# Expert weights in transfers of 1 MB, the input pack in two pieces, fewer products of zeros: an eight-core gated cross-attention kernel

### Which function is being tuned?

```python
# x (8, 128, 256), ctx (8, 128, 256); layernorm without gain, eps 1e-5
x = x + tanh(g_xattn[0]) * attention(layernorm(x), ctx, mask)          # softmax over masked keys
x = x + tanh(g_ffn[0])   * moe0(layernorm(x))   # 8 experts, 256 -> 1024 -> 256, gelu, top 2, biases
x = x + tanh(g_xattn[1]) * sigmoid_attention(layernorm(x), ctx)        # ctx @ sigmoid(x^T ctx / sqrt(128))
x = x + tanh(g_ffn[1])   * moe1(layernorm(x))   # 64 experts, 256 -> 176 -> 256, silu, top 6, and a shared
                                                # gated expert: silu(g) * u, width 352
```

### What was edited?

The down weights of unit v and the up weights of unit v+1 come in one transfer of 1 MB, into 12 slots for such pairs; the first up matrix has a transfer of its own. The pack comes in two transfers, and the router weights of layer 1 in a third behind the pairs of layer 0. The softmax's sum is taken by VectorE from the finished exponentials, and the exponential goes ahead of the centred context on ScalarE. The read of the first attention, the correction of x, the turning and the copying go in halves. The products of zeros behind the first seven are gone. Between the layers, the second half of the gathering product goes behind the products that spread the mean.

```diff
-UP_SLOTS, DOWN_SLOTS, SPLIT_SLOTS, HID_SLOTS = 14, 10, 6, 3
+PAIR_SLOTS, SPLIT_SLOTS, HID_SLOTS = 12, 6, 3
...
-WARM_START, WARM_SCORE0, WARM_SOFTMAX0, WARM_NORM1, WARM_NORM2 = 7, 2, 5, 0, 2
...
+        def up_of(v):
+            return weights_sb[:, (v - 1) % PAIR_SLOTS, 0:UP].rearrange("p (k f) -> p k f", k=KD)
+
+        def down_of(v):
+            return weights_sb[:, v % PAIR_SLOTS, UP:UP + DOWN]
+
...
-            def load_up(v):
-                if v >= UP_SLOTS:
-                    sp.wait_ge(up_done, ups_through(v - UP_SLOTS))
-                sp.dma_start(up_sb[:, v % UP_SLOTS].rearrange("p k f -> p (k f)"), w_up[v]
-                             ).then_inc(up_in[v % UP_SLOTS], 16)
-
-            def load_down(v):
-                if v >= DOWN_SLOTS:
-                    sp.wait_ge(w_lo, v - DOWN_SLOTS + 1)
-                sp.dma_start(down_sb[:, v % DOWN_SLOTS], w_down[v]).then_inc(down_in[v % DOWN_SLOTS], 16)
+            def load_pair(v):
+
+                if v >= PAIR_SLOTS - 1:
+                    sp.wait_ge(up_done, ups_through(v - PAIR_SLOTS + 1))
+                if v >= PAIR_SLOTS:
+                    sp.wait_ge(w_lo, v - PAIR_SLOTS + 1)
+                if v < UNITS - 1:
+                    sp.dma_start(weights_sb[:, v % PAIR_SLOTS], w_pairs[v]).then_inc(pair_in[v % PAIR_SLOTS], 16)
+                else:
+                    sp.dma_start(down_of(v), w_last).then_inc(pair_in[v % PAIR_SLOTS], 16)
 
             sp.dma_start(packed[:, X_T:CTX_T], pack[:, X_T:CTX_T]).then_inc(first_in, 16)
-            sp.dma_start(packed[:, X:CTX], pack[:, X:CTX]).then_inc(second_in, 16)
-            sp.dma_start(packed[:, CTX:PACK], pack[:, CTX:PACK]).then_inc(third_in, 16)
-
-            load_up(0)
+            sp.dma_start(packed[:, CTX_T:GATE1], pack[:, CTX_T:GATE1]).then_inc(second_in, 16)
+            sp.dma_start(up_of(0).rearrange("p k f -> p (k f)"), w_first).then_inc(first_up_in, 16)
             for v in range(FIRST1):
-                if v + 1 < FIRST1:
-                    load_up(v + 1)
-                load_down(v)
+                load_pair(v)
+            sp.dma_start(packed[:, GATE1:PACK], pack[:, GATE1:PACK]).then_inc(gate1_in, 16)
             sp.dma_start(sh_up_sb[:].rearrange("p k f -> p (k f)"), w_sh_up).then_inc(sh_up_in, 16)
             sp.dma_start(sh_down_sb[:], w_sh_down).then_inc(sh_down_in, 16)
             for v in range(FIRST1, UNITS):
-                load_up(v)
-                load_down(v)
+                load_pair(v)
             sp.wait_ge(x_final, 1)
             sp.dma_start(out, xs).then_inc(stored, 16)
             sp.wait_ge(stored, 16)
@@ -275,12 +277,17 @@
             def up(v):
                 task = ups_through(v) - 1
...
-                pe.wait_ge(up_in[v % UP_SLOTS], 16 * (v // UP_SLOTS + 1))
+                if v == 0:
+                    pe.wait_ge(first_up_in, 16)
+                else:
+                    pe.wait_ge(pair_in[(v - 1) % PAIR_SLOTS], 16 * ((v - 1) // PAIR_SLOTS + 1))
                 for c in range(CHUNKS):
                     for k in range(KD):
+                        if v == 0 and c == 0:
+                            pe.wait_ge(x_kept, k + 1)
                         if v == 1 and c == 0:
                             first_use(0, k)
-                        m = nc.tensor.matmul(dst[:, c * S:(c + 1) * S], up_sb[:, v % UP_SLOTS, k, c * P:(c + 1) * P],
+                        m = nc.tensor.matmul(dst[:, c * S:(c + 1) * S], up_of(v)[:, k, c * P:(c + 1) * P],
...
+            def gather_turned(k):
+
+                for h in range(KD):
+                    m = nc.tensor.matmul(ps_up[0][:, h * S:(h + 1) * S], score1[:, k, h * P:(h + 1) * P],
+                                         ctx_tg[:, k, :], start=False, stop=k == KD - 1 and h == KD - 1)
+                return m
...
             for k in range(KD):
                 m = nc.tensor.matmul(ps_a[:, 0:S], mean_of[:], x_in_t[:, k, :], start=k == 0, stop=k == KD - 1)
             m.then_inc(mean_done, 1)
-            keep_warm(WARM_SCORE0)
-            pe.wait_ge(ctx_t_in, 16)
+            pe.wait_ge(second_in, 16)
             pe.wait_ge(xc_ready, 1)
             for k in range(KD):
                 m = nc.tensor.matmul(ps_o[0][:, 0:S], xc_t[:, k, :], ctx_t[:, k, :], start=k == 0, stop=k == KD - 1)
@@ -360,21 +373,17 @@
             for k in range(KD):
                 m = nc.tensor.matmul(ps_m[:, 0:1], ctx_t[:, k, :], mean_of[:, 0:1], start=k == 0, stop=k == KD - 1)
             m.then_inc(ctx_mean_done, 1)
-            keep_warm(WARM_SOFTMAX0)
             pe.wait_ge(probs_ready, 1)
             nc.tensor.transpose(ps_b[:, 0:S], probs[:], ident[:]).then_inc(probs_turned, 1)
-            pe.wait_ge(third_in, 16)
             pe.wait_ge(probs_t_ready, 1)
             pe.wait_ge(ctx_c_ready, 1)
-            nc.tensor.matmul(ps_o[1][:, 0:D], probs_t[:], ctx_c[:], start=True, stop=True).then_inc(read0_done, 1)
+            for k in range(KD):
+                nc.tensor.matmul((ps_o[1], ps_a)[k][:, 0:P], probs_t[:], ctx_c[:, k * P:(k + 1) * P], start=True,
+                                 stop=True).then_inc(read0_done, 1)
             nc.tensor.matmul(ps_m[:, 0:D], probs_t[:], ctx_sb, start=True, stop=True).then_inc(read0_plain, 1)
-            keep_warm(WARM_NORM1)
-            pe.wait_ge(x_ready, 1)
-            for k in range(KD):
-                m = nc.tensor.transpose(ps_up[0][:, k * S:(k + 1) * S], xn[:, k * P:(k + 1) * P], ident[:])
-            m.then_inc(x_turned, 1)
-
-            pe.wait_ge(x_kept, 1)
+            for k in range(KD):
+                pe.wait_ge(x_ready, k + 1)
+                nc.tensor.transpose(ps_up[k][:, 0:S], xn[:, k * P:(k + 1) * P], ident[:]).then_inc(x_turned, 1)
             up(0)
             up(1)
...
-            keep_warm(WARM_NORM2)
             for k in range(KD):
                 pe.wait_ge(xn_ready[k], 1)
                 nc.tensor.matmul(ps_turn[k][:, 0:D], xn[:, k * P:(k + 1) * P], ctx_sb, start=True, stop=True
                                  ).then_inc(score1_done, 1)
             pe.wait_ge(ctx_tg_ready, 1)
-            for k in range(KD):
-                pe.wait_ge(score1_ready, k + 1)
-                for h in range(KD):
-                    m = nc.tensor.matmul(ps_up[0][:, h * S:(h + 1) * S], score1[:, k, h * P:(h + 1) * P],
-                                         ctx_tg[:, k, :], start=False, stop=k == KD - 1 and h == KD - 1)
-            m.then_inc(x_turned, 1)
-            pe.wait_ge(sums_ready, KD)
-            for k in range(KD):
+            pe.wait_ge(score1_ready, 1)
+            gather_turned(0)
+            for k in range(KD):
+                pe.wait_ge(sums_ready, k + 1)
                 m = nc.tensor.matmul(ps_o[0][:, 0:S], score_sum[:, k:k + 1].broadcast_to([P, P]),
                                      ctx_tg_mean[:, k, :], start=False, stop=k == KD - 1)
             m.then_inc(mean_spread, 1)
+            pe.wait_ge(score1_ready, KD)
+            gather_turned(1).then_inc(x_turned, 1)
             for k in range(KD):
                 m = nc.tensor.matmul(ps_m[:, 0:D], ctx_tg[:, k, :], score1[:, k, :], start=False, stop=k == KD - 1)
             m.then_inc(read1_done, 1)
             pe.wait_ge(xc_ready, 2)
+            pe.wait_ge(gate1_in, 16)
             gate(1)
...
                 nc.scalar.activation(act_sb[:, at % 2, 0:chunks, :].rearrange("p c s -> p (c s)"), src, ACT.Silu
                                      ).then_inc(act_done, 1)
 
-            act.dma_start(packed[:, CTX_T:X], pack[:, CTX_T:X]).then_inc(ctx_t_in, 16)
             act.dma_start(b2_sb[:], b2).then_inc(b2_in, 16)
             nc.scalar.preload_act_table(ACT.Exp)
-            act.wait_ge(third_in, 16)
+            act.wait_ge(second_in, 16)
             nc.scalar.activation(tanh_g[:], gains, ACT.Tanh).then_inc(gains_ready, 1)
 
             act.wait_ge(ctx_mean_done, 1)
             nc.scalar.activation(ctx_low[:], ps_m[:, 0:1], ACT.Copy, scale=-1.0).then_inc(ctx_low_ready, 1)
+            act.wait_ge(max_ready, 2)
+            nc.scalar.activation(probs[:], masked[:], ACT.Exp, bias=neg_max[:], scale=score_scale[:]
+                                 ).then_inc(probs_ready, 1)
             act.wait_ge(ctx_low_ready, 1)
             nc.scalar.activation(ctx_c[:], ctx_sb, ACT.Identity, bias=ctx_low[:]).then_inc(ctx_c_ready, 1)
-            act.wait_ge(max_ready, 1)
-            nc.scalar.activation(probs[:], masked[:], ACT.Exp, bias=neg_max[:], scale=score_scale[:],
-                                 accum_out=row_sum[:]).then_inc(probs_ready, 1)
             act.wait_ge(probs_turned, 1)
             nc.scalar.activation(probs_t[:], ps_b[:, 0:S], ACT.Copy).then_inc(probs_t_ready, 1)
             nc.scalar.preload_act_table(ACT.Gelu_apprx_tanh)
-            act.wait_ge(x_turned, 1)
-            nc.scalar.activation(xr_t[:].rearrange("p k s -> p (k s)"), ps_up[0][:, 0:D], ACT.Copy
-                                 ).then_inc(x_kept, 1)
```

(62 more changed lines are left out.)

### What did one profiled run look like?

One profiled execution on the slowest core, in us unless ns is written; L12 is line 12 of the kernel. 1 busy time (PEld: TensorE's weight loads), 2 busy tenths in 40 slices (PEclk: granted clock), 3 DMA queues, 4 the chain that ended last, 5 costly groups with the idle time before them and its releaser, 6 DMA issues.

```text
span 150.1 us, 2926 instructions; the slowest of 8 cores (149.0 to 150.2 us)
## 1 busy us (share of the span) xinstructions
PE 143.1 (95%) x1103; PEld 135.6 (90%) x1103; DVE 111.7 (74%) x198; ACT 92.3 (61%) x169; POOL 4.9 (3%) x14
## 2 busy tenths in 40 slices
PE   7969999999999997989999999999999999999992
PEld 7949999989999996978899999999999999999991
DVE  1466899878686768977589988787687886778862
ACT  3174967655567468848749877655776656766330
POOL 2101400000000000001100000000000000000000
DMA  5899999999999999999999999999999999910001
GB/s 114 205 306 321 334 335 336 334 334 335 334 334 300 278 297 364 316 321 352 329 319 331 338 333 333 312 306 349 336 305 326 343 321 335 320 70 0 0 4 35
DMA packets 11982, 42.01 MB, mean 280 GB/s; under 512 B 1336, under 2 KB 1984, under 8 KB 11968
## 3 DMA queue, kind: packets, MB, share of 16 engines
q1 hardware_dynamic: 11808, 41.68, 85.8%
q10 hardware_dynamic: 160, 0.14, 0.3%
HBM read 41.69 MB, written 0.13 MB: 279 GB/s over the span
## 4 chain that ended last, share of the span: by engine, by line
PE 78%; DMA 14%; ACT 2%; DVE 2%; issue 1%; SPq 0%; DVEq 0%
PE ps_up L283 37%; DMA down_sb<-in_w_down 14%; PE ps_o L320 13%; PE ps_o L322 7%; PE ps_o L309 3%; PE ps_up L256 3%; PE ps_o L311 3%; PE ps_o L310 3%; PE ps_up L295 2%; DVE packed L633 1%; PE ps_up L412 1%; ACT split L449 1%; DVE split L573 1%; ACT hid L471 1%; PE ps_m L421 1%
## 5 line engine op out<-in xcount | busy, mean ns | idle before, releaser
L283 PE MATMUL ps_up<-xt,up_sb 128*128 128x128 f32 x592 | 71.9, 275 | 0.0
L283 PEld LDWEIGHTS ps_up<-xt,up_sb 128*128 128x128 f32 x592 | 69.1, 192 | 0.8
L573 DVE TENSOR_TENSOR split<-down_sb,split 128x1024 fp32r<-128x1024 f32 x38 | 46.4, 1220 | 6.3 <-ACT split L449 6.3
L449 ACT ACTIVATE split<-down_sb 128x1024 fp32r<-128x1024 f32 x38 | 40.1, 1056 | 14.2 <-DMA down_sb<-in_w_down 14.2
L320 PE MATMUL ps_o<-split,hid_hi 128*128 128x512 f32 x84 | 31.8, 413 | 0.0
L583 DVE TENSOR_TENSOR hid_lo<-hid,hid_hi 128x512 fp32r<-128x512 f32 (+1 forms) x38 | 26.0, 684 | 1.0 <-ACT hid_hi L459 0.5
L482 ACT ACTIVATE act_sb<-ps_up 128x512 f32<-128x512 f32 x21 | 12.5, 596 | 19.2 <-PE ps_up L283 19.2
L643 DVE TENSOR_TENSOR hid<-act_sb,comb_t 128x512 f32<-128x512 f32 x21 | 14.5, 691 | 12.7 <-ACT act_sb L482 12.7
L322 PE MATMUL ps_o<-split,hid_lo 128*128 128x256 f32 x84 | 23.4, 279 | 0.0
L309 PE MATMUL ps_o<-split,hid_hi 128*128 128x256 f32 x68 | 20.4, 301 | 1.2 <-DVE packed L633 1.1
L471 ACT ACTIVATE hid<-ps_up,packed 128x128 f32<-128x128 f32 x60 | 17.0, 365 | 5.7 <-PE ps_up L283 5.7
(11 more groups left out here) (145 smaller groups left out, 80.6 us busy)
## 6 DMA issues: line engine op xcount, KB each, us to landing
up_sb<-in_w_up SPq DMA_DIRECT2D x38, 512.0 KB, 19.3
down_sb<-in_w_down SPq DMA_DIRECT2D x38, 512.0 KB, 19.2
sh_up_sb<-in_w_sh_up SPq DMA_DIRECT2D x1, 768.0 KB, 20.6
sh_down_sb<-in_w_sh_down SPq DMA_DIRECT2D x1, 384.0 KB, 20.2
packed<-in_pack SPq DMA_DIRECT2D x1, 238.0 KB, 5.0
packed<-in_pack SPq DMA_DIRECT2D x1, 144.0 KB, 4.0
packed<-in_pack ACTq DMA_DIRECT2D x1, 128.0 KB, 3.3
packed<-in_pack SPq DMA_DIRECT2D x1, 128.0 KB, 3.1
```

The lines of the kernel that those rows point to most:

```text
L283: m = nc.tensor.matmul(dst[:, c * S:(c + 1) * S], up_sb[:, v % UP_SLOTS, k, c * P:(c + 1) * P], (xr_t if v == 0 else xt)[:, k, :], start=k ...
L449: nc.scalar.activation(split[:, v % SPLIT_SLOTS, 0, :], down_sb[:, v % DOWN_SLOTS, :], ACT.Copy).then_inc(w_hi, 1)
L573: nc.vector.tensor_tensor(split[:, slot, 1, :], down_sb[:, v % DOWN_SLOTS, :], split[:, slot, 0, :].bitcast(F32), ALU.subtract).then_inc(w ...
```

### What were the times without the change?

| | us |
|---|---|
| timed, median of 3 | 154.24 |
| the profiled execution's own time | 151.99 |
| its span, slowest core (all cores 149.0 to 150.2) | 150.2 |
| TensorE busy | 143.1 (95%) |
| VectorE busy | 111.7 (74%) |
| ScalarE busy | 92.3 (61%) |
| DMA | 42.01 MB, mean 280 GB/s |

### Faster or slower?

The edit cost 1.1% of the run time.

The changed kernel takes 153.69 us against 152.05 us for the kernel before, medians of 22 runs each (the three runs above are among them): a ratio of 1.0107, 95% interval 1.0091 to 1.0122, or some 1.6 us more. The profiled execution took 153.71 us; its slowest core (5) spans 151.5 us. In the experiments some runs fell into a slower state, in which cores of one die show a lower clock; the ratios leave these runs out.

What follows compares the result with a forecast made beforehand. TensorE hardly stops from about 13 us, so only the head, its pace just after and the stretch between the layers count. 0.4 + 1.2 + 0, less 0.4, gave +1.2 us: 155.4 us, range 153.4 to 157.2.

Steps and rivals of the forecast that it cites:

- The direction: Whole kernel: the change makes it slower, chance 0.56; faster had 0.24 and within 0.5% had 0.20.
- the clock term: First units: without products of zeros TensorE idles from about 5.3 to 8 us and starts at slow pace, +1.2 us.
- The head: Up to the first expert product: pack lands near 7.8 us, some 5.3 us of work follows, product near 13.1, +0.4 us.
- the step that failed: Layer 0: weights arrive 1.5 us or more ahead of need, so transfers in pairs cost nothing there.
- smoother transfers: Weight transfers: 0.4 us taken off the sum for the chance that transfers in pairs run smoother.
- Between the layers: Between the layers: later unit-16 lower weights +0.3 us, new gathering order gives 0.4 back, later TensorE hides the rest: 0.
- the sum: Whole kernel: 0.4 + 1.2 + 0 = 1.6, less 0.4, so +1.2 us, 155.4 us.

### Why was the prediction right in direction and wrong in its parts?

**The main cause: without the products of zeros TensorE goes through the end of the head and the first unit at half pace.** The kernel before with nothing but those products taken out is slower by 1.06% (0.62 to 1.50), as much as the whole change (1.07%); putting them back into the changed kernel brings its ratio from 1.0107 to 0.9986 (0.9935 to 1.0037). A pass of a weight load takes 0.22 us through the first unit instead of 0.12, and where the profile records it, as on core 1, the granted clock reads 0.50 of 2.4 GHz, the 1.2 GHz level, from 10 to 15 us. TensorE had gone idle from 5.3 us, behind the mean, for the pack and then for the softmax; on core 1 the score product still ran at the fast pace at 7.2 us, with idle of 2.2 us ahead of it and 1.5 behind, and the clock fell after that. The Trainium skill, "TensorE: Matmul & The Clock Gate", section "HAM oscillation", tells of this: waits for transfers between bursts let the clock fall, and the next burst starts slow. The trace agrees that work behind such waits is slow, with 0.22 against 0.12 us a pass; of the two waits here only the first was for a transfer.

**The direction and the clock term held.** The forecast had 1.2 us for the slow first unit; it measured 1.02 on the mean of the cores (3.10 against 2.08 us) and 1.65 between the slowest cores of each kernel (3.54 against 1.89).

**The head: right on the slowest core by two errors that cancel.** The forecast was +0.4 us, from a pack landing near 7.8 us and 5.3 us of work behind it. On the slowest core the first expert product did move by 0.43 us (12.68 to 13.11). But the pack was there at 6.7 us, and the work behind it took 6.4. Behind the score product the work was priced with passes at the fast pace, in the same text that took the fast pace away from the units that follow. That the number came out is luck. With the zeros alone taken out of the kernel before, the first expert product came 0.82 us later on the mean core, although the pack was unchanged. The whole of the head is +0.93 on the mean core, and the merged transfer is 0.44 of it: with the pack in four pieces again the product came that much sooner. One part gave time back: from the score product to the first expert product the kernel before without its zeros needs 6.63 us, the changed kernel 6.13, with the merged pack and with four pieces alike. The 0.49 us are what is left for the new order of the softmax and the work in halves, which were not tried alone.

**Layer 0: the step that failed.** The forecast said that weights arrive 1.5 us or more ahead of need there, so that the form of the transfers costs nothing, and put a mere 0.4 us on smoother transfers. The weights did hold TensorE up: the kernel before lost 1.15 us of that stretch, on average, behind late down weights (49.02 against 47.87 us). How long weights land ahead of TensorE's own use is not the measure. On core 3 of the kernel before, down weights landed 6.0 us ahead of the product that uses them, and TensorE still waited 1.27 us: ScalarE and VectorE split them first (1.06 and 1.23 us), and VectorE's addition of an earlier expert's result, which TensorE needs before it can write that bank again, stands behind the split in VectorE's program. This is why the 1.94 us by which TensorE came late to the steady part of layer 0 shrank to 0.65 on the mean core. Nor is it mainly the pairs: with single transfers and no zeros the stretch is 47.96 us, with pairs and an early TensorE 48.37. Lateness alone gives back nearly as much as the change did, and the pairs' higher rate has little left to save. In pairs, 8 KB a partition instead of 4, the weights came at about 339 instead of 327 GB/s. The Trainium skill, "Perfetto Trace Analysis", section "DMA Optimizations", says that larger transfers use the memory's bandwidth better, and gives 2 KB made into 4 or 8 KB as its example; the trace agrees in direction, by 4%.

**Between the layers** the forecast was 0, with 0.3 us for down weights that come later. The stretch was 0.17 us shorter, where the new order of the gathering products was to give 0.4 for those 0.3. With the zeros alone taken out it stayed (5.47 against 5.46 us), so the gain is not theirs; the new order was not tried alone. The later arrival was hidden by the later TensorE, as forecast; where TensorE was early, in the kernel before with pairs, it did show (1.98 us of waiting on one core, 0.85 us of it passed on to TensorE).

**What the sum left out: the latest core.** The terms were those of one core, and the time is that of the slowest. The mean core lost 0.65 us, the latest 1.44. The merged pack makes the score product start between 5.77 and 7.17 us on the eight cores, where it was 5.59 to 6.12. With the pack in four pieces again the ratio falls from 1.0107 to 1.0037, the latest store from 149.41 to 148.20 us and the mean one from 148.33 to 147.71.

**The time itself.** The forecast was 155.4 us, and 153.69 were measured. The forecast step was +1.2 us (+0.75%), against +1.64 (1.07%), so the sum was 0.5 too low. It was laid on 154.24 us, the median of three runs, where 22 runs gave 152.05, and so the base was 2.2 too high; set against 152.05, 155.4 would be a loss of 3.35 us, twice the measured one. The profiled execution of the kernel before, with 151.99 us, had pointed that way.

**Open:** how far the effects add. Zeros out (+1.06%), pack merged (about +0.7%) and pairs (-0.45%, in an interval that reaches zero) come to +1.3%, the change to +1.07%, and the intervals are as wide as that difference. Zeros back and four pieces together was not tried.

### What carries over to other kernels?

A filler product is judged by the pace of the real ones behind it: read the time of one pass ahead of and behind each idle stretch, and price everything in between at the slow pace too, not only the big products. A stage whose input has just arrived in time absorbs lateness, so a gain or a loss ahead of it does not come through whole; follow the waits through every engine between the transfer and TensorE before calling a stage free of waiting. With several cores, a merged transfer is to be judged by when it lands on the latest.

### What was not expected of the hardware?

- The clock column can read 1.00 while the passes are slow: on core 5 of the changed kernel it did so from 7 to 17 us, with passes of 0.22 us up to 16.6. The Trainium skill, "TensorE: Matmul & The Clock Gate", section "Seeing it yourself", warns that clock records are not to be trusted one by one; here it was the cores that never reached the fast pace before the first unit (2, 5 and 7) that show 1.00, and those that reached it and fell that show 0.50.
- Products of zeros can harm: in the changed kernel with its zeros back, on a core where they started at half pace behind a late transfer, five of them took 2.48 us instead of 1.36 and held up real work by about 1 us.
- One core of the kernel before fell to half pace in spite of its zeros (core 2, clock 0.59 from 13 to 15 us; first unit 3.38 us instead of 1.89). Its layer 0 then took the shortest time of all, 48.25 us, and its store was issued no later than the others'.
